# Another layout of the x loads, another queue for the shared weights, another order of stores and expert loads in a mixture-of-experts kernel

**Profile.** How to read it: one execution, slowest core, us unless ns; L and a number is a source line. 1 busy time by engine, 2 the same in 40 slices (tenths; PEclk the granted TensorE clock), 3 DMA queues, 4 the chain that set the end, 5 groups by cost and what they waited for, 6 DMA issues and landing times.

```text
span 246.9 us, 3974 instructions
## 1 busy us (share of the span) xinstructions
PE 229.1 (93%) x1134; PEld 149.8 (61%) x1135; DVE 134.4 (54%) x270; ACT 79.1 (32%) x173; POOL 106.4 (43%) x132
## 2 busy tenths in 40 slices
PE   5989699999894999999999999999998979999994
PEld 5855255887643467677777677777775634444441
DVE  1399822599997963333332433333334301499885
ACT  1427666431570003333333333333333221110000
POOL 6891946610103644666656656666663330000000
PEclk9999979999999999999999999999999999999999
DMA  7999999999596389544445344544543125999934
GB/s 176 267 298 318 412 413 417 413 411 417 216 412 274 102 256 360 177 169 165 163 141 179 118 145 131 169 176 147 181 157 129 54 81 197 394 386 388 404 147 170
DMA packets 21931, 60.05 MB, mean 243 GB/s; under 512 B 2613, under 2 KB 2741, under 8 KB 21660
## 3 DMA queue, kind: packets, MB, share of 16 engines
q1 hardware_dynamic: 15164, 39.93, 43.8%
q0 software_dynamic: 5600, 17.83, 21.6%
q10 hardware_dynamic: 1152, 2.10, 3.1%
HBM read 43.07 MB, written 17.30 MB: 244 GB/s over the span
## 4 chain that ended last, share of the span: by engine, by line
PE 68%; DVE 18%; DMA 7%; issue 4%; ACT 2%; DVEq 1%; SPq 0%; ACTq 0%
PE psum L554 59%; DVE late_region L980 6%; PE psum L728 6%; DMA xt_rows<-r 5%; PE psum L741 2%; DMA xT<-cond_pack 2%; DVE r L980 2%; ACT r L833 1%; PE psum L600 1%; DVE xT L1263 1%; DVE xt_sb L1263 1%; DVE xT L980 1%; DVE r L1221 1%; DVE xt_sb L980 1%; DVE mixed_w L1017 0%
## 5 line engine op out<-in xcount | busy, mean ns | idle before, releaser
L554 PE MATMUL psum<-wexp,r 128*128 x272 | 68.8, 382 | 0.8 <-issue 0.8
L554 PEld LDWEIGHTS psum<-wexp,r 128*128 128x128 f32 x272 | 48.3, 190 | 23.7 <-issue 17.9
L980 DVE TENSOR_TENSOR r<-psum,ebias 128x256 f32<-128x256 f32 x34 | 14.4, 424 | 66.4 <-PE psum L554 66.4
L505 POOL DMA_INDIRECT expert_rows<-late_region,to_row x33 | 33.4, 1011 | 34.0 <-ACT late_region L927 25.0
L495 POOL DMA_INDIRECT late_region<-xt_rows,from_row x36 | 35.5, 986 | 18.4 <-issue 9.5
L554 PE MATMUL psum<-wexp,xt_sb 128*128 x68 | 34.9, 595 | 0.0
L921 ACT ACTIVATE r<-r 128x128 f32<-128x128 f32 x34 | 10.5, 309 | 57.5 <-DVE r L980 51.7
L554 PE MATMUL psum<-xT,shared_sb 128*128 128x512 f32 x64 | 27.9, 593 | 0.0
L927 ACT ACTIVATE late_region<-psum 128x512 f32<-128x512 f32 x34 | 20.3, 597 | 15.1 <-issue 8.4
L1221 DVE COPY r<-psum 128x512 f32<-128x512 f32 x36 | 24.5, 680 | 0.3 <-PE psum L728 0.3
L554 PE MATMUL psum<-x_split,w_split 128*128 128x512 f32 x96 | 22.9, 394 | 0.0
(11 more groups left out here) (190 smaller groups left out, 263.8 us busy)
## 6 DMA issues: line engine op xcount, KB each, us to landing
wexp<-expert_pack SPq DMA_DIRECT2D x16, 768.0 KB, 10.7
wexp<-expert_rows SPq DMA_DIRECT2D x8, 1024.0 KB, 13.1
xt_rows<-xt_sb SPq DMA_DIRECT2D x8, 256.0 KB, 11.1
xt_rows<-r SPq DMA_DIRECT2D x8, 256.0 KB, 10.7
x_early<-x SPq DMA_DIRECT2D x1, 2048.0 KB, 15.8
ebias<-expert_bias SPq DMA_DIRECT2D x1, 2048.0 KB, 11.8
out_dram<-x_early SPq DMA_DIRECT2D x8, 256.0 KB, 9.6
shared_sb<-shared_pack SPq DMA_DIRECT2D x1, 1536.0 KB, 19.2
```

What stands on the lines that cost most here:

```text
L505: nc.gpsimd.indirect_dma_start(out=y_dram[:, :], out_offset=bass.IndirectOffsetOnAxis(ap=rows.bitcast(U32), axis=0), in_=y_sb[:, slot, :], ...
L554: return nc.tensor.matmul(dst, lhsT, rhs, start=start, stop=stop)
L980: return nc.vector.tensor_tensor(dst, a, b, op)
```

**Timings so far.**

| what | value |
|---|---|
| time, median of 3 (lowest to highest) | 250.28 us (249.24 to 250.47) |
| the profiled execution: time, span | 248.78 us, 246.9 us |
| PE, DVE, ACT, POOL busy | 93%, 54%, 32%, 43% of the span |
| chain that ended last | PE 68%, DVE 18%, DMA 7%, issue 4%, ACT 2% |
| DMA | 60.05 MB, mean 243 GB/s |
| stores of mixed tiles (256 KB), issue to landing, median | 11.1 and 10.7 us |
| shared weights (1536 KB), issue to landing | 19.2 us |

**Reference program.**

```python
att = softmax((gelu(gelu(cond @ W0 + b0) @ W1 + b1) @ W2 + b2))
xt = einsum('boi,bih->boh', einsum('bk,koi->boi', att, weight), x) + (att @ bias_k)[:, :, None]
xt = xt.reshape(2048, 512)
scores = softmax(xt @ router_w + router_b) + router_bias      # 16 experts, 4 groups
gate = top 2 experts of the 2 best groups, with their scores
y = sum over experts e: gate[:, e] * ((silu(xt @ w1[e] + b1[e]) * (xt @ w2[e] + b2[e])) @ w3[e] + b3[e])
z = (silu(xt @ sw1 + sb1) * (xt @ sw2 + sb2)) @ sw3 + sb3
out = x + y + z
```

**Change tried.** x is loaded tile by tile, each transfer writing one tile over all 128 partitions (before: 32 partitions of four tiles). ScalarE issues two of these loads in place of eight, and the load of the shared weights after its last step in the conditioning network. SyncE's queue carries the other x loads, then the weights of three experts, then the stores of the mixed tiles; the first three stores that had an expert load behind them have none. GpSimd starts on `b3_sum` only after VectorE's third step of the conditioning network.

```diff
+    FIRST_EXPERTS = 3
...
-        def load_mixed(engine, g, row_groups):
-
-            for i in row_groups:
-                rows = x_rows[g * GN + i * P:g * GN + (i + 1) * P, :].rearrange("(s c) d -> c s d", c=IN_C)
-                x_tiles = x_early if g < EARLY else x_late
-                first = g * GT if g < EARLY else (g - EARLY) * GT
-                engine.dma_start(x_tiles[i * IN_C:(i + 1) * IN_C, first:first + GT, :], rows
-                                 ).then_inc(x_loaded[g], 16)
+        def load_mixed(engine, g, columns):
+
+            rows = x_rows[g * GN:(g + 1) * GN, :].rearrange("(i s c) d -> s i c d", s=BPT, c=IN_C)
+            for s in columns:
+                engine.dma_start(x_tile(g * GT + s), rows[s]).then_inc(x_loaded[g], 16)
...
             sp.dma_start(cond_in, cond_pack).then_inc(cond_loaded, 16)
+            load_mixed(sp, 0, (0, 1))
+            load_mixed(sp, 1, range(BPT))
             sp.dma_start(b3_sum, down_bias).then_inc(b3_loaded, 16)
-            for g in range(NG):
-                load_mixed(sp, g, (0, 1))
-                if g == 0:
-                    sp.dma_start(router_sb[:, :], router_pack).then_inc(router_loaded, 16)
-            sp.dma_start(shared_sb[:, :], shared_pack).then_inc(shared_loaded, 16)
-
-
+            sp.dma_start(router_sb[:, :], router_pack).then_inc(router_loaded, 16)
+            for g in range(2, NG):
+                load_mixed(sp, g, range(BPT))
+
+
+            def load_expert(place):
+                sp.dma_start(wexp[:, place, :], expert_pack[place]).then_inc(half_loaded[int(place < HALF)], 16)
+
+            for place in range(HALF, HALF + FIRST_EXPERTS):
+                load_expert(place)
             for t in range(NT):
                 sp.wait_ge(xt_ready, t + 1)
                 sp.dma_start(xt_dram[t * P:(t + 1) * P, :], xt_ring[t % XR]).then_inc(xt_stored[t % XR], 16)
-                if t % 2 == 1:
-                    place = HALF + t // 2
-                    sp.dma_start(wexp[:, place, :], expert_pack[place]).then_inc(half_loaded[0], 16)
+                if t % 2 == 1 and t // 2 >= FIRST_EXPERTS:
+                    load_expert(HALF + t // 2)
...
             pool.wait_ge(b3_loaded, 16)
+            pool.wait_ge(dve_cond, 3)
...
-            for g in range(NG):
-                load_mixed(act, g, (2, 3))
+            load_mixed(act, 0, (2, 3))
...
             nc.scalar.activation(att_e, att, ACT.Exp, accum_out=att_sum).then_inc(act_cond, 1)
+            act.dma_start(shared_sb[:, :], shared_pack).then_inc(shared_loaded, 16)
```

More of the change, by code:

```diff
@@ L376, in _ @@
                     sp.wait_ge(up_done, EARLY * IB)
-                sp.dma_start(wexp[:, place, :], expert_pack[place]).then_inc(half_loaded[1], 16)
+                load_expert(place)
             sp.wait_ge(down_done, EARLY * GT)
```

**Outcome.** Change in run time: +14.9%.

The kernel became slower: 285.91 us (283.59 to 287.79, median of 10) against 249.38 us (246.61 to 254.30, median of 10 executions of the kernel before), a ratio of 1.149 with a 95% interval of 1.143 to 1.155. The forecast was 246.5 us. The profiled execution of the changed kernel has a span of 285.3 us and a mean granted clock of TensorE of 0.908 (0.993 before).

A forecast was written before the change was run, and what follows sets the result against it. The prediction took the kernel, up to about 42 us, to be bound by mixed-tile ring slots waiting for stores queued behind loads. Its sum was 250.3 - 4 + 0.3, about 246.5 us, range 243.5 to 249.6.

The forecast's parts named there:

- x over 128 partitions runs near 400 GB/s: Load of x: at this rate tile 0 is stored at about 24 us and tile 5 at about 27 us.
- The limit that it found: Mixed tiles, up to about 42 us: slots wait for stores queued behind loads; one store holds the chain 23.52 to 36.17 us.
- The rival: Early stretch: x stays near 300 GB/s, tile 0 is stored at 31 us, total 251.5 us; slower given 0.13.
- The gain of 4 us: Mixed-tile stretch: earlier stores shorten ScalarE's gaps of 0.80, 1.82, 0.42 us and tile 12's delay, about 1 us; estimated 4 us.
- The 9 us by which tile 5's store was to come sooner: Mixed-tile stores: the store comes 9 us sooner, an upper bound on the gain because ScalarE is nearly busy.
- The 0.3 us for GpSimd's later bias work: GpSimd's held-back bias work: may run against VectorE longer, a loss of 0.3 us.

**Why the prediction was wrong.**

**The main cause is the form of the x load.** The new transfer reads one tile as 4 blocks of 32 rows, where the old read 32 rows of 4 blocks. While only x moved, the DMA share was 0.26 to 0.27 and the rate 100 GB/s, so the third group of x landed at 42.0 us and the last at 56.1 us, against 19.7 and 22.3 us before. With the old form put back alone, the kernel fell from 285.9 to 258.2 us. Loading the same 128 partitions from 128 consecutive rows, all else but the mixed values alike, had all of x landed by 21.5 us, with the DMA at 410 GB/s, and the kernel took 250.9 us. The new form by itself, put into the kernel before, brought that from 249.3 to 279.6 us.

**How the form does it.** A share of 0.26 of 16 engines is the work of 4.2 engines, and the source's outermost dimension has 4 entries; with 32 or 128 there the share was 1.03 to 1.09. The trace's record of the loads' semaphores says the same more directly: a load of the new form left 5 increments, one about when its issue ended and four when it landed; a load of the old form, or from consecutive rows, left 16. That the limit is not one queue's issuing is shown with the new form in the kernel before, where two queues issued x together and the rate was again 102 GB/s. The trace does not number the DMA engines. That it was the same four each time is inferred from that rate, and from the store of tile 0 in the changed kernel: 12 of its 16 increments came at 54.5 to 55.3 us, the other four only at 61.0 to 62.4 us. The Trainium skill, "DMA: Bandwidth & Descriptors", section "Why a DMA increments its semaphore by 16 and not by 1", states such a rule: a transfer issued from SyncE or ScalarE runs on the largest number of engines, up to 16, that divides the sizes of the slowest dimensions of both sides. For 4 blocks into 128 partitions that gives 4. The 4.2 engines' worth and the four increments at landing agree with it.

**The step that failed: "x over 128 partitions runs near 400 GB/s".** The prediction took the rate from the number of partitions written, as the weights' 415 GB/s suggested. Partitions were only half of the matter. A transfer over 128 partitions ran at 410 GB/s from consecutive rows and at 100 GB/s from 4 blocks. What should have raised the question is in the diff: the new source pattern begins with a dimension of 4.

**The limit that it found was the right place, but it cut the other way.** The prediction held that a slot of the ring, which may be rewritten only when its old tile is stored, waits for that store, and the stores queue behind loads. That is where the loss grew: tile 8 came 35.9 us later, after a wait of 24.84 us. SyncE could not issue the store of tile 0 before 45.85 us, as its own x issues ran until 41.4 us, held to the pace of the loads (2.3 us each against 0.6 us), and three expert loads followed. Then the store shared a full DMA with the experts and the rest of x, and its last four increments came 7 us behind the other twelve: it landed at 62.37 us, and tile 8 was written from 62.45 us.

**The rival had the right sign and the right cause, but far too small a size.** A slower x was named as the strongest way to lose, but with 300 GB/s and 251.5 us. The measured 100 GB/s put the store of tile 0 not at 31 but at 62 us, and the time at 285.9 us.

**The gain of 4 us did not appear either, even at the rate hoped for.** With x loaded from consecutive rows and the DMA at 410 GB/s, the ratio to the kernel before was 1.007 (1.002 to 1.012). The prediction put the store of tile 0 at 24 us, after 8.7 MB and its own 0.26 MB. In that run's profile the wait for it ended at 27.81 us, when the DMA had moved about 9.9 MB (6 us each at 232, 342, 410 and 411 GB/s, and 3.8 us at 405). By these rates the 9.0 MB had moved only at 25.5 us, as the first 12 us ran below 400 GB/s. The other 2.3 us are about 0.9 MB that stands behind this store in the queue and had moved by then, so a count of the bytes ahead gives too early a time. The 9 us by which tile 5's store was to come sooner (36.17 less 27) were also read off another tile: the store from 23.52 to 36.17 us is the seventh that SyncE issued, tile 6's. Tile 5's landed at 33.70 us, so 27 us would have been 6.7 us sooner. And a store that is one wait in a chain is not a gain by its length: the three experts set ahead of it cost 5.8 us with the slow load (285.9 to 280.1 us without them) and 4.5 us with the old load (258.2 to 253.8 us).

**Where the prediction held.** Nothing behind the routing lost: from the last logits to the end the changed kernel took 202.9 us against 201.6 us, 1.3 us of the 38.4 us by which the span grew. The 0.3 us for GpSimd's later bias work was not tested by itself.

**What to carry to other kernels.**

Before a load is reshaped, look at the outermost dimension on both sides of the transfer, not only at the partitions it writes: here 4 blocks outside cost three quarters of the rate, and a DMA share stuck near a quarter while the engines waited for the data was its mark in the profile. A slow transfer also holds the engine that issues it, and with it all that this engine's queue has behind it; a ring whose slots wait for stores on that queue turns a slow load into idle time of every engine. Judge a reordering by what reaches the waited-for store last, and test the rate and the order apart, since either can hide the other.

**What the runs showed of the hardware.**

- An issue of 256 KB took SyncE about 0.4 to 0.6 us on average before, and 2.3 us on average and up to 8.23 us in the changed kernel; with the new form in the kernel before, ScalarE's eight issues held it until 24.57 us. The issuing instruction does not merely hand over its work; by these rows it can be held while earlier transfers drain.
- Loads into 32 partitions at a time, mostly on one queue, moved 213 to 220 GB/s with a DMA share of 1.08 to 1.09, and 264 to 306 GB/s when two queues wrote different blocks of partitions. The Trainium skill, "SBUF — State Buffer", section "Door 1: The DMA port swizzle", gives partitions 0 to 31 an asymptote of about 218 GB/s, since they reach 8 of 16 ports; the 213 to 220 GB/s agree.
- Sixteen products of 32x32 by 32x512 (32 instructions in the trace) took 1.15 us when four in a row read the same 32 partitions and wrote to four blocks, and 3.64 us when each read the block that it wrote to, both at a granted clock of 1.00. The cause is open.
- TensorE's granted clock was 0.50, the level of 1.2 GHz, from 42 to 72 us of the changed kernel, of which it was idle from 44.3 to 63.2 us; the mixing of the last group took 2.02 us there. What that cost is not separated: from tile 8 to the last logits 20.0 us passed, against 18.7 us before, but the 18.7 us contain waits for stores and a stretch at a granted clock of 0.73.
